# Four graph blocks in one kernel: gate products interleaved with transposes, slot bias added in its bank, scatters one fetch later, the second layer's norm three tiles back

## Chip, cores and metric

One core of one Trainium2 chip runs the whole program. The metric is the device time of one execution in microseconds (us), the median over runs; lower is better.

## What is computed

A graph with 1250 nodes, 512 features each, and 20000 edges passes through four blocks; after each block comes `x = layernorm(x + block(x))`.

```
L0:  feat = x @ W.T + b; out = sum over edges of w * feat[tar], + feat / deg
L1:  gates = softmax(x @ gate_W + gate_b); the two best of 4 experts per node
     expert: twice  h = relu(mean_neighbours(h) @ Wl + bl + h @ Wr)
     out = sum of the two chosen experts, each times its gate
L2:  h = x @ W_self.T + mean_neighbours(x) @ W_neigh.T + bias; out = layernorm(h)*gamma+beta
L3:  msg = relu(x[src] + edge_attr @ W_edge + b_edge); aggregate by dst; MLP 512-1024-512
     with layer norms and gelu, residual, norm, MLP, norm
```

## The kernel before

The engines have a program each and meet by semaphores: PE multiplies, DVE and ACT move data between PSUM banks and SBUF, POOL (GpSimd) issues the indirect DMAs and small norm arithmetic, SP issues the other DMAs. The order on each engine is the order in which its program is written, and `need(engine, semaphore, value)` is a wait that is left out where the value is not positive. The 1250 nodes are 10 tiles of 128 (`NT`), the edges 157 tiles of 128 (`RT`, `ET`). Exact f32 products are made of three passes over a high and a low part (`_hi`, `_lo`).

Front (0 to about 105 us): `build(t)` on PE multiplies two one-hot matrices of edge tile t, made by DVE (`key_onehot`, L1282, which waits until PE has used tile t-6; `lo_onehots`, L1277) and ACT (L928, L932), into adjacency blocks, and a third, `onehot_hi` (L1330, one DVE instruction for all 157 tiles, ahead of t = 2). At t = 8 DVE also computes `violations` (L1288 to L1298), a test of the edge lists that nothing on PE waits for. DVE runs two or so tiles ahead of PE where it can. Transposes (L1975) and the layer-0 product (L1960 to L1962) lie between edge tiles.

Gate (161 to 185 us): PE aggregates layer 0 (L2033 to L2036), transposes x of all ten tiles (L2045, four transposes a tile, two PSUM banks in turn, each emptied by ACT L1004, ACT L1001 makes the high part), then multiplies all ten by `gate_w`, which has 4 columns (L2050: four f32 products a tile, two passes each in the profile, so 80 in all), then begins the first expert aggregate (L2069, 20 products a tile). DVE waits for the logits at L1426 and picks two experts for each node.

Experts (to 640 us): the first expert layer is made for all nodes, the second only for the chosen (node, expert) pairs, which fill 23 `SLOTS` of 128 rows.

Slots (640 to 809 us), in slot s: PE multiplies h rows (12 products of 512 columns, L2147 to L2149), transposes the rows that slot s+2 needs (`slot_transpose`, L2113 for h and L2118 for the aggregate), and multiplies the aggregate rows (12 more). POOL fetches both row sets for the slot after that with gathers (L810, L815), then issues the scatter of the result three slots behind (L804). `slot_hi` (ACT L1057, L1060) and `slot_lo` (DVE L1590, L1593) empty the transposes. `slot_bias` (DVE L1624) adds the bias from the bank into `slot_out`, after the scatter of the slot before has landed; `slot_relu` (ACT L1088) scales it in place; then the scatter goes. `routed_hi` (ACT L1052) and `routed_lo` (DVE L1496) split the second layer's eight weights; the last three lie in the slots' start. SP reloads seven tiles of x by one DMA (L642) once ten slots are done, and three more (L650) behind the stage.

Rows back (809 to 848 us): SP loads the two scattered rows of each node (`rows_back`, L648), DVE adds, norms follow.

Layer 2 (848 to 954 us), for tile n: PE transposes x and its aggregate (L2182, L2184), ACT `x_agg2_hi` (L1132, L1133) and DVE `l2_split` (L1682, L1683) empty them, PE makes 24 products, DVE `l2_bias_stats` (L1690 to L1695) and `l2_affine` (L1701 to L1713) finish the block's norm, POOL makes the outer norm's numbers, ACT `x3_norm` (L1138) writes x, DVE `table` (L1718) adds b_edge for the table of the next block, whose edges start at 957 us.

Of the kernel before, what the change touches and what calls it, by code (L numbers as in the profile page):

```python
# [25 lines left out]
ALU = mybir.AluOpType  # L26
# [136 lines left out]
def build(nc, x, xt, src_order, dst_order, src, dst, w0, b0, gate_w, gate_b, w1, b1, w2, l2_bias, l2_gamma, l2_beta,  # L163
          edge_attr, w_edge, b_edge, eps, w3, v1, v2, out):
    ctx = ExitStack()
    with ctx:
# [384 lines left out]
        def _(sp):  # L551
# [89 lines left out]
            sp.wait_ge(second_linear_done, FREE_PLACE)  # L641
            sp.dma_start(x_nodes[:, 3:, :], x1_spill[:, 3:, :]).then_inc(x1_reloaded[0], 16)  # L642
            sp.wait_ge(second_linear_done, SLOTS)
            sp.wait_ge(slot_out_stored, 16 * SLOTS)
            for i in range(NT):
# [3 lines left out]
                if i == 1:  # L649
                    sp.dma_start(x_nodes[:, 0:3, :], x1_spill[:, 0:3, :]).then_inc(x1_reloaded[1], 16)  # L650
# [87 lines left out]
        def _(g):  # L738
# [68 lines left out]
            for s_ in range(SLOTS):  # L807
# [9 lines left out]
                if s_ >= 3:  # L817
                    slot_scatter(s_ - 3)
            for s_ in range(SLOTS - 3, SLOTS):
                slot_scatter(s_)  # L820
# [99 lines left out]
        def _(a):  # L920
# [165 lines left out]
            def slot_relu(s_):  # L1086
                a.wait_ge(slot_biased, s_ + 1)
                nc.scalar.activation(slot_out[:], slot_out[:], ACT.Relu, scale=record_gate[:, s_, 2:3]).then_inc(slot_out_ready, 1)  # L1088
# [62 lines left out]
            x3_norm(0)  # L1151
            x_agg2_hi(3)
            agg2_scaled(9)
            x3_norm(1)
            for n in range(4, NT):
                x_agg2_hi(n)
                x3_norm(n - 2)
# [98 lines left out]
        def _(v):  # L1256
# [22 lines left out]

            def key_onehot(t):  # L1280
# [41 lines left out]
            for t in range(RT + 18):  # L1322
# [297 lines left out]
            def slot_bias(s_):  # L1620
                place = v.value_load(slot_place[0:1, 1, s_:s_ + 1], min_val=0, max_val=NE - 1)
                v.wait_ge(second_linear_done, s_ + 1)
                need(v, slot_out_stored, 16 * s_)
                nc.vector.tensor_tensor(slot_out[:], psum_bank[4 + s_ % 2], bias1_second[:, bass.ds(place, 1)].rearrange("p a f -> p (a f)"),  # L1624
                                        ALU.add).then_inc(slot_biased, 1)

            for s_ in range(1, SLOTS):
                slot_lo(s_)
                if s_ == 1:
                    routed_lo(5)  # L1630
                    routed_lo(6)
                    v.wait_ge(expert_bias_first_loaded, 16 * (NE + 2))
                if s_ == 2:
                    routed_lo(7)
                if s_ == 3:
                    v.wait_ge(expert_bias_first_loaded, 16 * 2 * NE)
                slot_bias(s_ - 1)
            slot_bias(SLOTS - 1)

            def gated(n):  # L1640
                b = n % 2
                v.wait_ge(rows_back_loaded[n % 2], 16 * (n // 2 + 1))
                v.wait_ge(x1_reloaded[BACK[n] < 3], 16)
# [284 lines left out]
        def _(pe):  # L1928
# [3 lines left out]
            def build(t):  # L1932
# [16 lines left out]
                if t == 0:  # L1949
                    pe.wait_ge(hi_ready, 1)  # L1950
# [88 lines left out]
            pe.wait_ge(gate_loaded, 32)  # L2039
            for n in range(NT):  # L2040
                pe.wait_ge(layer_output_ready, n + 1)
                if n >= 2:
# [353 lines left out]
```

## Time and profile before

| | |
|---|---|
| median of 3 runs | 1488.5 us (1486.71 to 1488.7) |
| profiled execution | 1486.17 us, span 1484.4 us |
| mean granted PE clock | 0.973 |
| busy: PE, DVE, ACT, POOL | 92%, 57%, 34%, 28% of the span |
| instructions | 18607 |

The profile is one execution. Its span is 1.8 us shorter than its own device time; what lies around the span isn't in the trace. A row of the timeline names the start, the duration, the engine and line, output and inputs, and in square brackets the idle time ahead of it and what ended that. The granted clock is 1.00 where PE runs at 2.4 GHz and 0.50 where it runs at 1.2 GHz.

### The profile page before, as it was taken

What the parts mean: (1) busy time and instruction counts of PE and PEld (TensorE: products, weight loads), DVE (VectorE), ACT (ScalarE), POOL (GpSimd) and SP (SyncE); (2) the same over time, 40 slices, a digit from 0 to 9 for tenths busy, and PEclk for the clock granted to TensorE, in tenths of its full rate; (3) what the DMA queues carried; (4) which work ended last, traced back from release to release, by engine and by line L of the source; (5) the groups of instructions that cost most, each with busy time, mean ns of one, the idle gap of its engine ahead of it and who ended that gap; (6) DMA issues with size and microseconds to landing.
All of it is one profiled execution on the core that took longest, in us unless ns stands there. A gap on an engine that the chain in (4) does not pass through costs nothing.

```text
span 1484.4 us, 18607 instructions
## 1 busy us (share of the span) xinstructions
PE 1365.2 (92%) x6325; PEld 1074.6 (72%) x6325; DVE 843.4 (57%) x1457; ACT 509.7 (34%) x859; POOL 417.8 (28%) x562
## 2 busy tenths in 40 slices
PE   6889999999999999989896898499999979999996
PEld 4658787888888888868785687366666657778884
DVE  7766534423514224333223748689898856996555
ACT  7760212322222222422221522145555533322220
POOL 1001100000031000134342402388888844432111
PEclk9999899999999999999998999799999999999998
DMA  3010101122221211653433501377887751100111
GB/s 116 1 72 29 71 29 59 57 85 79 85 86 51 93 71 44 227 191 107 157 117 127 190 15 62 133 248 253 250 251 244 237 185 43 36 23 28 43 43 50
DMA packets 60815, 159.12 MB, mean 107 GB/s; under 512 B 9408, under 2 KB 9920, under 8 KB 57920
## 3 DMA queue, kind: packets, MB, share of 16 engines
q1 hardware_dynamic: 42016, 98.75, 19.2%
q0 software_dynamic: 18720, 59.30, 12.7%
q8 instruction: 51, 0.84, 0.2%
q14 instruction: 28, 0.23, 0.1%
HBM read 120.45 MB, written 37.57 MB: 106 GB/s over the span
## 4 chain that ended last, share of the span: by engine, by line
PE 56%; DVE 14%; POOL 9%; DMA 9%; issue 6%; ACT 4%; SPq 0%; DVEq 0%; POOLq 0%; ACTq 0%
PE banks L2105 12%; PE banks L2081 8%; PE banks L2083 8%; PE banks L2082 8%; PE banks L2033 3%; PE banks L2069 3%; DMA gathered<-x_table,src_index 3%; POOL gathered L854 3%; POOL gathered_more L854 3%; DMA gathered_more<-x_table,src_index 2%; PE banks L2147 2%; PE banks L2148 2%; PE banks L2149 2%; POOL edge_attr_split L845 2%; DVE banks L1766 2%
## 5 line engine op out<-in xcount | busy, mean ns | idle before, releaser
L2105 PE MATMUL banks<-h_split,adj_src_dst 128*128 128x512 f32 x800 | 182.5, 389 | 0.0
L2105 PEld LDWEIGHTS banks<-h_split,adj_src_dst 128*128 128x128 f32 x800 | 150.1, 188 | 31.0
L2081 PE MATMUL banks<-w_first,x_agg_split 128*128 128x512 f32 x400 | 156.8, 392 | 2.1 <-DVE x_agg_split L1683 1.1
L2082 PE MATMUL banks<-w_first,x_agg_split 128*128 128x512 f32 x400 | 155.7, 389 | 0.0
L2083 PE MATMUL banks<-w_first,x_agg_split 128*128 128x512 f32 x400 | 155.7, 389 | 0.0
L2081 PE MATMUL banks<-w_hi,split 128*128 128x512 f32 x312 | 127.1, 407 | 6.5 <-DVE split L1806 5.0
L2083 PE MATMUL banks<-w_hi,split 128*128 128x512 f32 x312 | 122.9, 394 | 0.0
L2082 PE MATMUL banks<-w_lo,split 128*128 128x512 f32 x312 | 122.6, 393 | 0.0
L1485 DVE TENSOR_TENSOR h_nodes<-banks,bias_first 128x512 f32<-128x512 f32 x40 | 27.7, 692 | 133.6 <-PE banks L2083 133.6
L1178 ACT ACTIVATE messages<-banks 128x512 fp32r<-128x512 f32 x118 | 70.6, 599 | 82.6 <-DVE banks L1766 81.5
L795 POOL DMA_INDIRECT slot_table<-records,slot_of x20 | 20.7, 1034 | 273.4 <-DVE place_f L1571 239.9
L2249 PE MATMUL banks<-w_edge_split,edge_attr_split 128*128 128x512 f32 x157 | 80.3, 512 | 15.2 <-POOL edge_attr_split L845 15.1
L2081 PEld LDWEIGHTS banks<-w_first,x_agg_split 128*128 128x128 f32 x400 | 75.1, 188 | 18.0 <-DVE x_agg_split L1683 1.5
L2083 PEld LDWEIGHTS banks<-w_first,x_agg_split 128*128 128x128 f32 x400 | 75.1, 188 | 15.8
L2082 PEld LDWEIGHTS banks<-w_first,x_agg_split 128*128 128x128 f32 x400 | 75.1, 188 | 15.1
L854 POOL DMA_INDIRECT gathered<-x_table,src_index x80 | 78.3, 979 | 24.7 <-issue 17.4
L1038 ACT ACTIVATE h_split<-h_nodes 128x512 fp32r<-128x512 f32 x40 | 25.3, 632 | 162.0 <-DVE h_nodes L1485 162.0
L1744 DVE SCALAR_TENSOR_TENSOR messages<-banks,messages 128x512 fp32r<-128x512 f32 x118 | 80.2, 680 | 0.4
L854 POOL DMA_INDIRECT gathered_more<-x_table,src_index x77 | 74.2, 963 | 20.7 <-issue 17.3
L2147 PE MATMUL banks<-w_routed,slot_split 128*128 x184 | 75.2, 408 | 3.1 <-DVE slot_split L1590 3.1
L2231 PE MATMUL banks<-messages,onehot_dst_r 128*128 128x512 f32 x145 | 61.7, 426 | 16.8 <-DVE messages L1744 16.4
L2081 PEld LDWEIGHTS banks<-w_hi,split 128*128 128x128 f32 x312 | 59.3, 190 | 21.3 <-DVE split L1806 8.7
(303 smaller groups left out, 2999.6 us busy)
## 6 DMA issues: line engine op xcount, KB each, us to landing
h_rows<-h_nodes SPq DMA_DIRECT2D x40, 256.0 KB, 2.0
agg_rows<-agg_nodes SPq DMA_DIRECT2D x40, 256.0 KB, 2.0
edge_attr_raw<-in_edge_attr_dram SPq DMA_DIRECT2D x40, 256.0 KB, 2.7
w_stage<-in_w_dram SPq DMA_DIRECT2D x9, 1024.0 KB, 5.1
w_routed_raw<-in_w_dram SPq DMA_DIRECT2D x8, 1024.0 KB, 6.6
w_raw<-in_w_dram SPq DMA_DIRECT2D x32, 256.0 KB, 3.7
rows_back<-slot_outputs SPq DMA_DIRECT2D x10, 512.0 KB, 3.8
x_for_residual<-x_spill SPq DMA_DIRECT2D x20, 256.0 KB, 2.6
```

The lines of the kernel that those rows point to most:

```text
L854: g.indirect_dma_start(gathered(t), None, x3_table[:, :], bass.IndirectOffsetOnAxis(ap=src_index[:, t:t + 1], axis=0)).then_inc(rows_gathe ...
L1178: nc.scalar.activation(to, psum_bank[r % 4], ACT.Relu).then_inc(message_hi, 1)
L1744: nc.vector.scalar_tensor_tensor(messages[:, at, 1], psum_bank[at], 0.0, messages[:, at, 0].bitcast(F32), ALU.max, ALU.subtract).then_inc( ...
L2033: nc.tensor.matmul(psum_bank[b], adj_dst_src[:, k, n * P:(n + 1) * P], g[:, k, :], start=k == 0 and g is g1_hi, stop=False)
L2069: last = nc.tensor.matmul(psum_bank[2 + n % 2], adj_src_dst[:, k, n * P:(n + 1) * P], g[:, k, :], start=k == 0 and g is g1_hi, stop=k == N ...
L2081: nc.tensor.matmul(out, xh[:, c], wh[:, k, :], start=start and k == 0, stop=False)
L2082: nc.tensor.matmul(out, xh[:, c], wl[:, k, :], start=False, stop=False)
L2083: last = nc.tensor.matmul(out, xl[:, c], wh[:, k, :], start=False, stop=stop and k == KT - 1)
L2105: last = nc.tensor.matmul(psum_bank[2 + m % 2], adj_src_dst[:, k, n * P:(n + 1) * P], h_split[:, half, k], start=k == 0 and half == 0, sto ...
L2147: nc.tensor.matmul(out_, slot_split[:, x, 0, c], hi, start=first and k == 0, stop=False)
L2231: nc.tensor.matmul(psum_bank[4 + w % 2], onehot_dst_r[:, r % 8, i], messages[:, r % 4, 0], start=first, stop=False)
L2249: nc.tensor.matmul(psum_bank[r % 4], edge_attr_split[:, b, 0, c], w_edge_split[:, 0], start=True, stop=False)
```

## The change

Six edits. (1) `onehot_hi` is made in two pieces, 16 tiles at t = 1 and the rest at t = 6, and `violations` moves from t = 8 to t = 44. (2) The gate products of tile n-1 stand right behind the transposes of tile n. (3) The slot bias is added in its PSUM bank; the relu reads the bank, writes `slot_out` and takes over the wait for the last scatter; the bank is free for PE after the relu and not after the bias; scatters stand four slots behind the fetches; the first two biases stand ahead of the last three weight splits on DVE. (4) The reload of seven tiles is seven DMAs of one tile, one after each slot from the tenth on; the reload of three stands two `rows_back` loads later. (5) In layer 2, x3_norm stands behind `x_agg2_hi` three tiles on, where it stood two tiles on and ahead of its neighbour for the first two; `table` stands one tile later. (6) The waits that count these follow.

```diff
@@ SP
-            sp.wait_ge(second_linear_done, FREE_PLACE)
-            sp.dma_start(x_nodes[:, 3:, :], x1_spill[:, 3:, :]).then_inc(x1_reloaded[0], 16)
+            for n in range(3, NT):
+                sp.wait_ge(second_linear_done, FREE_PLACE + n - 3)
+                sp.dma_start(x_nodes[:, n, :], x1_spill[:, n, :]).then_inc(x1_reloaded[0], 16)
...
-                if i == 1:
+                if i == 3:
                     sp.dma_start(x_nodes[:, 0:3, :], x1_spill[:, 0:3, :]).then_inc(x1_reloaded[1], 16)
@@ POOL
-                if s_ >= 3:
-                    slot_scatter(s_ - 3)
-            for s_ in range(SLOTS - 3, SLOTS):
+                if s_ >= 4:
+                    slot_scatter(s_ - 4)
+            for s_ in range(SLOTS - 4, SLOTS):
                 slot_scatter(s_)
@@ ACT
             def slot_relu(s_):
                 a.wait_ge(slot_biased, s_ + 1)
-                nc.scalar.activation(slot_out[:], slot_out[:], ACT.Relu, scale=record_gate[:, s_, 2:3]).then_inc(slot_out_ready, 1)
+                need(a, slot_out_stored, 16 * s_)
+                nc.scalar.activation(slot_out[:], psum_bank[4 + s_ % 2], ACT.Relu, scale=record_gate[:, s_, 2:3]).then_inc(slot_out_ready, 1)
...
-            x3_norm(0)
             x_agg2_hi(3)
             agg2_scaled(9)
-            x3_norm(1)
+            x3_norm(0)
             for n in range(4, NT):
                 x_agg2_hi(n)
-                x3_norm(n - 2)
+                x3_norm(n - 3)
+            x3_norm(NT - 3)
             x3_norm(NT - 2)
@@ DVE
                 if t == 1:
-                    wide = [P, ET, NT]
-                    nc.vector.tensor_tensor(onehot_hi[:], ten_neg[:].unsqueeze(1).to_broadcast(wide),
-                                            hi_neg[:].unsqueeze(2).to_broadcast(wide), ALU.is_equal).then_inc(hi_ready, 1)
-                if t == 8:
+                    hi_onehots(0, 16)
+                if t == 6:
+                    hi_onehots(16, ET)
+                if t == 44:
                     violations()
...
             def slot_bias(s_):
                 v.wait_ge(second_linear_done, s_ + 1)
-                need(v, slot_out_stored, 16 * s_)
-                nc.vector.tensor_tensor(slot_out[:], psum_bank[4 + s_ % 2], bias1_second[:, bass.ds(place, 1)].rearrange("p a f -> p (a f)"),
+                nc.vector.tensor_tensor(psum_bank[4 + s_ % 2], psum_bank[4 + s_ % 2], bias1_second[:, bass.ds(place, 1)].rearrange("p a f -> p (a f)"),
                                         ALU.add).then_inc(slot_biased, 1)
             for s_ in range(1, SLOTS):
                 slot_lo(s_)
                 if s_ == 1:
-                    routed_lo(5)
-                    routed_lo(6)
                     v.wait_ge(expert_bias_first_loaded, 16 * (NE + 2))
-                if s_ == 2:
-                    routed_lo(7)
                 if s_ == 3:
                     v.wait_ge(expert_bias_first_loaded, 16 * 2 * NE)
                 slot_bias(s_ - 1)
+                if s_ == 1:
+                    routed_lo(5)
+                    routed_lo(6)
+                if s_ == 2:
+                    routed_lo(7)
...
-                if n >= 1:
-                    table(n - 1)
+                if n >= 2:
+                    table(n - 2)
                 if n + 2 < NT:
                     l2_split(n + 2, n % 2)
                 l2_affine(n, n % 2)
+            table(NT - 2)
             table(NT - 1)
@@ PE
+            def gate_logit(n):
+                pe.wait_ge(l1_xt_ready, n + 1)
+                for k in range(KT):
+                    last = nc.tensor.matmul(psum_bank[7][:, n * NE:(n + 1) * NE], x1_t[:, n, k * P:(k + 1) * P], gate_w_sb[:, k, :],
+                                            start=k == 0, stop=k == KT - 1)
+                last.then_inc(l1_logits_done, 1)
             pe.wait_ge(gate_loaded, 32)
-            for n in range(NT):
+            for n in range(NT + 1):
...
+                if n >= 1:
+                    gate_logit(n - 1)
...
-                need(pe, slot_biased, s_ - 1)
+                need(pe, slot_out_ready, s_ - 1)
```

In the order of PE's instructions the gate stage stood as follows before; L2035 and L2036 end the layer-0 aggregate, L2069 begins the first expert aggregate, and a number behind x counts instructions of one form in a row.

```order
L2035 MATMUL banks<-g_hi,ident_r 128x512
L2036 MATMUL banks<-g_lo,ident_r 128x512
L2045 MATMUL banks<-ident,x_nodes 128x128 x40
L2050 MATMUL banks<-gate_w,x_transposed 128x4 x40
L2069 MATMUL banks<-g_hi,adj_src_dst 128x512
```

The same place of PE's program after the change (L2064 are the transposes, L2053 the gate products, L2046 and L2047 what L2035 and L2036 were):

```order
L2046 MATMUL banks<-g_hi,ident_r 128x512
L2047 MATMUL banks<-g_lo,ident_r 128x512
L2064 MATMUL banks<-ident,x_nodes 128x128 x8
L2053 MATMUL banks<-gate_w,x_transposed 128x4 x4
L2064 MATMUL banks<-ident,x_nodes 128x128 x4
L2053 MATMUL banks<-gate_w,x_transposed 128x4 x4
...
L2064 MATMUL banks<-ident,x_nodes 128x128 x4
L2053 MATMUL banks<-gate_w,x_transposed 128x4 x8
L2084 MATMUL banks<-g_hi,adj_src_dst 128x512
```

The same 40 transposes and 40 products are issued, four products behind every four transposes from the second tile on.

DVE at the start of the slots before: L1590 and L1593 are `slot_lo` of slot 1 and, below, of slot 2, L1496 the weight splits 5 and 6, L1621 the read of the expert's number, L1624 `slot_bias(0)`.

```order
L1590 SCALAR_TENSOR_TENSOR slot_split<-banks,slot_split 128x512
L1593 TENSOR_TENSOR slot_split<-banks,slot_split 128x512
L1496 TENSOR_TENSOR w_routed_153<-w_routed_raw_163,w_routed_153 128x2048
L1496 TENSOR_TENSOR w_routed_152<-w_routed_raw_161,w_routed_152 128x2048
L1621 TENSOR_LOAD slot_place
L1621 ISA x2
L1624 ISA
L1624 TENSOR_TENSOR slot_out<-banks,bias_second 128x512
L1590 SCALAR_TENSOR_TENSOR slot_split<-banks,slot_split 128x512
```

And after (L1597 and L1600 are `slot_lo`, L1503 the splits, L1630 `slot_bias(0)`):

```order
L1597 SCALAR_TENSOR_TENSOR slot_split<-banks,slot_split 128x512
L1600 TENSOR_TENSOR slot_split<-banks,slot_split 128x512
L1628 TENSOR_LOAD slot_place
L1628 ISA x2
L1630 ISA
L1630 TENSOR_TENSOR banks<-banks,bias_second 128x512
L1503 TENSOR_TENSOR w_routed_153<-w_routed_raw_163,w_routed_153 128x2048
L1503 TENSOR_TENSOR w_routed_152<-w_routed_raw_161,w_routed_152 128x2048
L1597 SCALAR_TENSOR_TENSOR slot_split<-banks,slot_split 128x512
```

The bias has moved ahead of both splits, and its result stays in the bank.

ACT in layer 2 before: L1126 scales an aggregate, L1132 and L1133 are `x_agg2_hi`, L1138 is `x3_norm`, of tiles 0, 1 and 2 in these rows.

```order
L1133 CAST x_agg_split_0_179<-banks 128x512
L1126 ACTIVATE agg_nodes<-banks,deg_inv 128x512
L1138 ACTIVATE x_nodes<-z_183,outer_shift,outer_rstd 128x512
L1132 CAST x_agg_split_1_180<-banks 128x512
L1133 CAST x_agg_split_1_180<-banks 128x512
L1126 ACTIVATE agg_nodes<-banks,deg_inv 128x512
L1138 ACTIVATE x_nodes<-z_183,outer_shift,outer_rstd 128x512
L1132 CAST x_agg_split_0_179<-banks 128x512
L1133 CAST x_agg_split_0_179<-banks 128x512
L1138 ACTIVATE x_nodes<-z_183,outer_shift,outer_rstd 128x512
```

And after (L1134 and L1135 are `x_agg2_hi`, L1140 is `x3_norm`, of tiles 0 and 1):

```order
L1135 CAST x_agg_split_0_179<-banks 128x512
L1128 ACTIVATE agg_nodes<-banks,deg_inv 128x512
L1134 CAST x_agg_split_1_180<-banks 128x512
L1135 CAST x_agg_split_1_180<-banks 128x512
L1128 ACTIVATE agg_nodes<-banks,deg_inv 128x512
L1140 ACTIVATE x_nodes<-z_183,outer_shift,outer_rstd 128x512
L1134 CAST x_agg_split_0_179<-banks 128x512
L1135 CAST x_agg_split_0_179<-banks 128x512
L1140 ACTIVATE x_nodes<-z_183,outer_shift,outer_rstd 128x512
```

Each norm now stands behind the casts of one tile more.

## Rows read from the trace of the kernel before

**Rows 1.** Timeline, front: start, duration, engine, line, output, inputs, [idle, releaser]

```profile
10.47 0.23 DVE L1288 CAST dst_f<-dst_int 128x160 f32<-128x160 int32 x1
12.27 0.81 DVE L1298 TENSOR_REDUCE violation_sums<-violations 128x1 f32<-128x640 f32 x1
...
20.23 0.38 PE L1944 MATMUL banks<-onehot_key,onehot_lo 128*128 128x240 bf16 x2 [0.47 <-DVE onehot_key L1282]
24.41 0.59 ACT L946 CAST adj_dst_src<-banks 128x512 fp32r<-128x512 f32 x1 [1.37 <-PE banks L1975]
...
34.21 0.69 DVE L1319 CAST adj_dst_src<-banks 128x512 fp32r<-128x512 f32 x1 [2.53 <-PE banks L1975]
```

**Rows 2.** Timeline of PE, gate stage

```profile
169.21 0.63 PE L2045 MATMUL banks<-ident,x_nodes 128*128 128x128 f32 x4 [0.38 <-ACT x_transposed L1004]
...
170.69 13.96 PE L2050 MATMUL banks<-gate_w,x_transposed 128*128 128x4 f32 x80
184.50 0.77 PE L2069 MATMUL banks<-g_hi,adj_src_dst 128*128 128x512 f32 x1
```

**Rows 3.** Windows, gate stage: window, length, busy of each engine (instructions), PE clock, DMA, GB/s

```profile
168.00:170.00 2.00, 1.25 (x8) 0.83 (x8) 2.00 (x5) 2.00 (x6) 0.00 (x0) 1.00 0.06 23
172.00:174.00 2.00, 2.00 (x20) 2.00 (x19) 0.39 (x1) 0.09 (x1) 0.00 (x0) 1.00 0.47 66
...
176.00:178.00 2.00, 2.00 (x11) 2.00 (x11) 0.00 (x0) 0.00 (x0) 0.00 (x0) 0.50 0.31 131
```

**Rows 4.** Timeline, start of the slots and two free-running ones

```profile
655.40 1.00 POOL L804 DMA_INDIRECT slot_outputs<-slot_out,slot_records  x1 [10.01 <-ACT slot_out L1088]
656.59 0.49 PE L2147 MATMUL banks<-w_routed,slot_split 128*128 x1 [3.07 <-DVE slot_split L1590]
...
678.35 0.60 PE L2113 MATMUL banks<-ident,slot_gathered 128*128 128x128 f32 x4
...
684.69 0.60 PE L2113 MATMUL banks<-ident,slot_gathered 128*128 128x128 f32 x4
```

**Rows 5.** Chain that ended last, slots: start, length, what (the late fetches)

```profile
657.97 5.35 DMA slot_gathered<-agg_rows,slot_records
...
737.57 5.04 DMA slot_gathered<-agg_rows,slot_records
...
778.34 4.60 DMA slot_gathered<-agg_rows,slot_records
```

**Rows 6.** Timeline of ACT, PE, POOL and SP queue, at the reload of x

```profile
714.05 0.33 SPq L642 DMA_DIRECT2D x_nodes<-x_spill  x1
...
716.27 0.72 ACT L1088 ACTIVATE slot_out<-slot_out,slot_records 128x512 f32<-128x512 f32 x1 [1.58 <-DVE slot_out L1624]
716.58 0.60 PE L2113 MATMUL banks<-ident,slot_gathered 128*128 128x128 f32 x4
717.27 1.00 POOL L804 DMA_INDIRECT slot_outputs<-slot_out,slot_records  x1 [2.86 <-ACT slot_out L1088]
...
720.50 1.12 PE L2118 MATMUL banks<-ident,slot_gathered 128*128 128x128 f32 x4 [3.31 <-DMA slot_gathered<-agg_rows,slot_records]
...
727.94 0.60 PE L2113 MATMUL banks<-ident,slot_gathered 128*128 128x128 f32 x4
```

**Rows 7.** DMA issues, 640 to 812 us: count, median us to landing

```profile
slot_outputs<-slot_out,slot_records POOLq DMA_INDIRECT x23, 2.7
...
slot_gathered<-agg_rows,slot_records POOLq DMA_INDIRECT x20, 3.5
```

**Rows 8.** Timeline of ACT and DVE, layer 2

```profile
902.19 0.69 DVE L1718 TENSOR_TENSOR table_rows<-x_nodes,b_edge 128x512 f32<-128x512 f32 x1 [0.55 <-ACT x_nodes L1138]
903.15 0.69 DVE L1682 TENSOR_TENSOR x_agg_split<-banks,x_agg_split 128x512 fp32r<-128x512 f32 x1 [0.27 <-ACT x_agg_split L1133]
...
953.54 0.89 DVE L1718 TENSOR_TENSOR table_rows<-x_nodes,b_edge 128x512 f32<-128x512 f32 x1 [2.18 <-ACT x_nodes L1138]
```

**Rows 9.** Windows, one tile of layer 2 (columns as in rows 3)

```profile
912.50:920.23 7.73, 6.56 (x32) 5.26 (x32) 6.41 (x12) 1.77 (x3) 1.80 (x6) 1.00 0.18 68
```

More of the change, by code:

```diff
@@ L1278, in lo_onehots, with hi_onehots @@
                                         lo_f32[:, 4 * group:4 * group + 4].unsqueeze(2).to_broadcast(wide), ALU.is_equal).then_inc(lo_ready_dve, 1)
+            def hi_onehots(lo, hi):
+                wide = [P, hi - lo, NT]
+                nc.vector.tensor_tensor(onehot_hi[:, lo:hi], ten_neg[:].unsqueeze(1).to_broadcast(wide),
+                                        hi_neg[:, lo:hi].unsqueeze(2).to_broadcast(wide), ALU.is_equal).then_inc(hi_ready, 1)
             def key_onehot(t):
@@ L1642, in gated @@
                 v.wait_ge(rows_back_loaded[n % 2], 16 * (n // 2 + 1))
-                v.wait_ge(x1_reloaded[BACK[n] < 3], 16)
+                if BACK[n] < 3:
+                    v.wait_ge(x1_reloaded[1], 16)
+                else:
+                    v.wait_ge(x1_reloaded[0], 16 * (NT - 3))
                 need(v, layer_output_ready, n - 1, N_L1)
@@ L1948, in build @@
                         last.then_inc(block_done, 1)
-                if t == 0:
-                    pe.wait_ge(hi_ready, 1)
+                if t in (0, 16):
+                    pe.wait_ge(hi_ready, 1 if t == 0 else 2)
                 nc.tensor.matmul(psum_bank[7][:, 0:NT], onehot_lo[:, t % 16], onehot_hi[:, t], start=t == 0, stop=t == RT - 1).then_inc(onehots_used, 1)
@@ L2036, in _ @@
                 nc.tensor.matmul(psum_bank[b], ident_r[:], g1_lo[:, n, :], start=False, stop=True).then_inc(aggregated, 1)
-            pe.wait_ge(gate_loaded, 32)
-            for n in range(NT):
-                pe.wait_ge(layer_output_ready, n + 1)
-                if n >= 2:
-                    pe.wait_ge(l1_xt_ready, n - 1)
-                for k in range(KT):
-                    last = nc.tensor.transpose(psum_bank[n % 2][:, P * k:P * (k + 1)], x_nodes[:, n, k * P:(k + 1) * P], ident[:])
-                last.then_inc(node_rows_transposed, 1)
-            for n in range(NT):
+            def gate_logit(n):
                 pe.wait_ge(l1_xt_ready, n + 1)
@@ L2052, in _ @@
                 last.then_inc(l1_logits_done, 1)
+            pe.wait_ge(gate_loaded, 32)
+            for n in range(NT + 1):
+                if n < NT:
+                    pe.wait_ge(layer_output_ready, n + 1)
+                    if n >= 2:
+                        pe.wait_ge(l1_xt_ready, n - 1)
+                    for k in range(KT):
+                        last = nc.tensor.transpose(psum_bank[n % 2][:, P * k:P * (k + 1)], x_nodes[:, n, k * P:(k + 1) * P], ident[:])
+                    last.then_inc(node_rows_transposed, 1)
+                if n >= 1:
+                    gate_logit(n - 1)
             def l1_agg_transpose(n):
```

## The prediction, made before the changed kernel ran

> **What bounds the kernel now.** I read the page first: PE is busy 92% of the span, so most of the time PE itself is the bound and only its waits and its cold stretches can be won. Then I went through the chain of work that ended last, the list of waits and the timelines of the places that the diff touches. The reader should look for two things: a PE row with an idle time in brackets, and a window whose PE clock is 0.50, where full "busy" hides half speed.
>
> In the front, DVE works without a gap from 5 to 20 us and PE waits 0.47 for its keys at 20.23. ACT has 1.37 to spare at 24.41, and DVE waits 2.53 for PE ahead of L1319 at 34.21 [rows 1]. In the gate stage PE transposes four blocks a tile and then idles 0.38 for ACT's copy; behind the transposes 80 gate passes take 13.96 us [rows 2]. The windows say why it is so long: 20 passes in 2 us at clock 1.00, 11 in 2 us at clock 0.50 [rows 3]. In the slots a free PE needs 6.34 us a slot (678.35 to 684.69) [rows 4], but POOL waits 10.01 ahead of its first scatter and PE 3.07 behind DVE [rows 4]; the fetches behind such a scatter are late four times (the chain holds landings of 5.35, 5.04, 5.17 and 4.60 where 3.5 is the median) [rows 5, 7], and once more at the reload of x, where PE waits 3.31 [rows 6]. In layer 2 a tile takes 7.73, though PE is busy 6.56 of them and DVE 6.41 [rows 9]: DVE waits 0.55 and 0.27 for ACT, which does the norm first and the casts behind it [rows 8].
>
> **The change part by part.** The sum is made against the profiled execution, 1486.2 us, 2.3 under the median of the runs.
>
> *Front.* Moving `violations` away takes 2.6 us (10.47 to 12.27 + 0.81) out of DVE's early stretch [rows 1]. The gain isn't 2.6: key_onehot waits for PE to have used the tile six back, so DVE can't run on, and PE at tiles 4 and 8 waits as much for ACT's one-hots. From the PE rows at its warm speed I place its arrival behind the wait of 20.23 at about 19.3, 0.9 earlier. ACT's 1.37 of idle covers that [rows 1]. At t = 44 the 2.6 us fall into the 2.53 that DVE waits at L1319 [rows 1]: nothing; if that cover were gone, up to 2.6. The split of `onehot_hi` costs one more instruction and lets PE's tile 0 go earlier, but ACT's first group holds tile 4 as before: nothing. Front: −0.9, between 0 and −1.7.
>
> *Gate.* Before, a tile of transposes costs 1.0 us, which is ACT's two operations (L1001 and L1004) and not PE's 0.63. After, PE has 0.42 of transposes (0.63 less the tail of the last one, which the next instruction overlaps) and 8 passes of the rate at full clock, 8 × 0.091 = 0.73 a tile (20 to 22 in 2 us) [rows 2, 3]: 1.15 us, a little over ACT's 1.0, so PE becomes the bound of the loop. Two tiles are transposed by 162.7 and eight follow at 1.15 with the ten products between: last products done at about 173.8, where L2069 starts at 184.50 now [rows 2]: −10.7. The first aggregate tile then runs warm: the first product at 184.50 shows 0.77 where a warm one in the slots shows 0.49, and some eight of them come at 0.427 apart where warm ones come at 0.2275, so −1.6 [rows 2, 4]. Nothing else is late by then: features, weights and high parts of x are made by 172.4, and DVE's choice of experts moves along with the logits. Gate: −12.3.
>
> That rests on the clock. In the rows, transposes alone, with a third of PE idle, held 1.00 for 9 us (the window at 168 is one of them), and gate products alone, which began at 170.69, had lost it by 176 [rows 2, 3]. The mix has no idle time in it. If the clock fell in it near 166.5, the rest would cost 2.3 a tile, the aggregate would start at 180.6 and cold: −3.9. That is the other bound.
>
> The Trainium skill ("TensorE: Matmul & The Clock Gate", Part 4: PE-mode transpose) says that the full clock doesn't engage for transposes, which aren't counted as busy PE. By it the mixed loop has little that holds the clock, and the gate term would be the −3.9. The trace disagrees for the transposes as this kernel issues them: their windows read 1.00 [rows 3].
>
> I take −12.3; the fall of the clock is rival A.
>
> *Start of the slots.* `slot_bias(0)` no longer stands behind two weight splits of 2.29 each, so relu(0) is done some 3 us earlier, and above all POOL no longer holds the fetch for slot 4 behind scatter(0): the 10.01 of waiting is in front of a gather that could have gone at about 650.3 [rows 4]. The fetch for slot 4 then lands near 657 and not 5.35 after 657.97 [rows 5]. PE starts the half product at 654.45 (DVE's `slot_lo` right behind its splits) and not 656.59 [rows 4], then neither waits at the transposes nor falls to clock 0.50 for 12 products (664 to 669, 0.427 a piece and not 0.2275). The end of that slot comes at 660.8 and not 669.4: −8.6. Bound below: −4, if only the 2.1 and half of the cold stretch go.
>
> *Reload.* One DMA of 1792 KB, issued at 714.05, met the aggregate's gather. From transposes to transposes 11.36 us passed (716.58 to 727.94) where 6.34 is free: 5.0 [rows 4, 6]. Seven pieces of 256 KB meet seven gathers for a seventh of the time each, and the gather now has slack: −5.0, with a bound of −2 if each piece leaves 0.4 us of wait.
>
> *One fetch later.* Before, POOL scatters 0.69 behind the transposes (717.27 against 716.58), then fetches h and the aggregate: the second lands 3.5 after an issue 3.3 behind the transposes, 6.8, where the next ones want it at 6.8: no slack [rows 6, 7]. So the three late landings at 737.57 to 778.34 each went straight into PE's time: 1.5 + 1.7 + 1.1 over the median, less a little, 4.0 [rows 5, 7]. After, both gathers go first; the aggregate lands 1.5 + 3.5 = 5.0 behind the transposes, with over 1.4 us of slack: −4.0, with a bound of 0 if they come late for another reason.
> The price is a new wait: relu(s) needs scatter(s-1) landed. The scatter goes 2.8 behind the transposes and lands 2.7 later, at 5.5 [rows 7]; the relu is wanted at 6.1 (its 716.27 is 0.3 ahead of transposes that come every 6.34) [rows 4, 6]. So it waits for nothing up to a landing of 3.3. Behind it on ACT stands `slot_hi`, which PE's next half product wants, so each us beyond that, less what the half product still hides, is PE's. The move of bias and relu to the bank costs nothing: DVE's instruction keeps its length, and both engines are idle most of the stage.
>
> *Layer 2.* With the norm three tiles back, the casts are ready when DVE comes to them, and the table is of a tile long normed. The 0.55 and the 0.27 go, with their two short issue gaps 0.86 a tile: 7.73 to 6.87, DVE-bound; PE with 24 × 0.2275 + 0.88 = 6.34 stays under it [rows 8, 9]. The first two tiles gain 1.1 together, five gain 0.86 each, and the last two, which have no casts, 0.55 each. The table of tile 8 falls into DVE's wait of 2.18 ahead of the last one at 953.54, which comes at 947.0 [rows 8]: −6.5. Bounds: 0 if something else paces the loop, −7.
>
> **Sum:** 0.9 + 12.3 + 8.6 + 5.0 + 4.0 + 6.5 = 37.3, so 1448.9 for a profiled execution, and with the 2.3 between it and the median **1451 us**. All six are in places where PE's or DVE's chain ends last now, and none covers another, so they add.
>
> **The rivals.**
> A. The clock falls in the mixed gate loop. For it: products alone lose it. Against it: transposes alone don't, and the mix leaves PE no gap [rows 2, 3]. It gives back 8.4: 1460. Chance 0.16. The rule of the Trainium skill's page "TensorE: Matmul & The Clock Gate" leads to this one.
> B. The slots keep half of their waits, because late landings come from traffic and not from the order on POOL, or because each of the seven reload pieces costs some. For it: 4.60 to 5.35 us where nothing was reloaded [rows 5]. Against it: a slack of 1.4 takes nearly all of that. It gives back 8.8 of 17.6: 1460. Chance 0.2.
> C. Layer 2 is held by something else once the norm is moved, such as PE's 6.56 of 7.73 [rows 9]: 1457. Chance 0.05. A and B together, 1468, are in their chances by 0.03.
> D. Slower than before. ACT's new wait stands ahead of `slot_hi`. It decides from a landing of 3.3 us on; to turn a gain of 37 into a loss over 20 slots it must cost 2 us a slot, so scatters that land 5.3 or later in every slot, against a median of 2.7 with gathers beside them [rows 7]. It would give 1492. Chance 0.03.
> E. The changes do nothing where they are, because PE is 92% busy. Against it: each removed wait is in a row with PE or the chain on it. Chance 0.02.
>
> **How the numbers follow.** My forecast has 0.54, with its own range of 1446 to 1455. The other cases lie mostly above, so the range of 8 in 10 goes from 1445 to 1462, which takes in A, B and C alone. A difference under 0.2%, 3 us, can't be told from none here. Faster than that 0.95, within it 0.02, slower 0.03.
>
> **What would show it.** Front: L1319 of tile 44 no later, PE's wait at 20.23 earlier by a us. Gate: transposes and gate products alternating at 1.15 a tile, windows of 1.00, L2069's successor at about 173. Slots: 23 slots at 6.34 with no clock of 0.50 but at the start, POOL's wait ahead of the gathers gone, and ACT's relu released by DVE and not by the DMA. Layer 2: z every 6.87 us and no ACT wait on DVE. I am wrong if windows of 0.50 stand in the gate loop, if PE rows in the slots name `slot_gathered` or `slot_split` as releaser more than once or twice, or if DVE still waits for ACT in layer 2.

## The result and the profile after

| | before | changed |
|---|---|---|
| median | 1487.6 us (4 runs) | 1464.0 us (1461.16 to 1466.99, 4 runs) |
| ratio to before | | 0.9845, interval 0.9828 to 0.9862 |
| profiled execution | 1486.17 us | 1464.98 us |
| span | 1484.4 us | 1463.3 us |

The change wins 23.6 us where 37 were forecast, and 1464.0 lies above the range of 1445 to 1462. Cut at the same events in both traces, the stages took (us):

| from, to | before | changed | difference | forecast |
|---|---|---|---|---|
| start, first transposes of the gate stage | 161.72 | 163.65 | +1.9 | −0.9 |
| to the first expert product | 76.31 | 73.54 | −2.8 | −12.3 |
| to the first slot product | 401.58 | 401.60 | 0.0 | 0 |
| to the first rows_back | 169.20 | 151.65 | −17.5 | −17.6 |
| to the last table | 144.73 | 138.51 | −6.2 | −6.5 |
| to the end of the span | 530.86 | 534.35 | +3.5 | 0 |

"The first expert product" is the first one by `w_first` (L2081 before), behind the first aggregates. In these two traces slots and layer 2 came out to within 0.3 (more traces correct that for the slots, below). The gate stage gave a quarter of its term. Here is its timeline in the changed kernel (PE; L2064 transposes, L2053 gate products, L2084 the first aggregate product), against [rows 2]:

```profile
163.65 1.04 PE L2064 MATMUL banks<-ident,x_nodes 128*128 128x128 f32 x8
165.00 1.05 PE L2053 MATMUL banks<-gate_w,x_transposed 128*128 128x4 f32 x8 [0.32 <-ACT x_transposed L1005]
165.92 0.63 PE L2064 MATMUL banks<-ident,x_nodes 128*128 128x128 f32 x4
166.39 0.95 PE L2053 MATMUL banks<-gate_w,x_transposed 128*128 128x4 f32 x8
...
170.40 1.71 PE L2053 MATMUL banks<-gate_w,x_transposed 128*128 128x4 f32 x8
171.97 1.09 PE L2064 MATMUL banks<-ident,x_nodes 128*128 128x128 f32 x4
...
180.22 3.41 PE L2053 MATMUL banks<-gate_w,x_transposed 128*128 128x4 f32 x16
183.49 0.77 PE L2084 MATMUL banks<-g_hi,adj_src_dst 128*128 128x512 f32 x1
```

And its windows (columns as in [rows 3]):

```profile
166.00:168.00 2.00, 2.00 (x21) 2.00 (x20) 2.00 (x4) 1.64 (x4) 1.85 (x7) 1.00 0.00 0
168.00:170.00 2.00, 2.00 (x20) 2.00 (x20) 1.97 (x5) 1.82 (x4) 0.03 (x2) 1.00 0.62 252
170.00:172.00 2.00, 2.00 (x13) 2.00 (x11) 1.92 (x5) 1.44 (x3) 0.00 (x0) 0.51 0.03 10
...
178.00:180.00 2.00, 2.00 (x10) 2.00 (x11) 0.69 (x1) 1.10 (x2) 0.00 (x0) 0.50 0.00 0
```

Look first at the pairs of rows. At 165.92 a tile of transposes and one of products follow each other every 1.28 us without a gap: PE is the bound of the loop, as forecast, though at 1.28 and not at 1.15. From 170 on the same pair takes 2.45, the windows read 0.50, which is 1.2 GHz, and the last products end 20 us after the first transposes. A busy column of 2.00 in every window says nothing of this; the clock column does.

The slots, in a stretch of ACT, PE and POOL, against [rows 6]:

```profile
690.00 0.95 POOL L816 DMA_INDIRECT slot_gathered<-agg_rows,slot_records  x1 [0.31 <-issue]
691.25 1.00 POOL L805 DMA_INDIRECT slot_outputs<-slot_out,slot_records  x1 [0.30 <-issue]
694.40 0.69 ACT L1090 ACTIVATE slot_out<-banks,slot_records 128x512 f32<-128x512 f32 x1 [2.09 <-DMA slot_outputs<-slot_out,slot_records]
...
700.53 0.60 PE L2128 MATMUL banks<-ident,slot_gathered 128*128 128x128 f32 x4
703.92 1.00 POOL L805 DMA_INDIRECT slot_outputs<-slot_out,slot_records  x1 [0.30 <-issue]
706.86 0.60 PE L2128 MATMUL banks<-ident,slot_gathered 128*128 128x128 f32 x4
```

PE's transposes come every 6.33, POOL issues both gathers ahead of the scatter, and the relu does wait for the scatter of the slot before (19 times, 48.1 us in all by the list of waits), but PE doesn't. In all the stage there are three waits of PE, all short: 0.38 and 1.14 for the fetch at 648 to 650, and 0.45 at 730, behind a scatter that landed in 4.92. The scatter goes 3.39 behind the transposes (703.92 against 700.53).

Layer 2, DVE, one tile, and its window (from one start of `l2_affine`'s z to the next), against [rows 8, 9]:

```profile
895.92 0.69 DVE L1728 TENSOR_TENSOR table_rows<-x_nodes,b_edge 128x512 f32<-128x512 f32 x1
896.53 0.68 DVE L1692 TENSOR_TENSOR x_agg_split<-banks,x_agg_split 128x512 fp32r<-128x512 f32 x1
...
928.95 0.89 DVE L1728 TENSOR_TENSOR table_rows<-x_nodes,b_edge 128x512 f32<-128x512 f32 x1 [1.96 <-ACT x_nodes L1140]
```

```profile
897.81:904.56 6.75, 6.75 (x36) 5.63 (x34) 6.25 (x13) 1.89 (x3) 2.20 (x6) 1.00 0.20 77
```

In the steady tiles neither table nor split has a bracket any more, a tile takes 6.75 and not 7.73, and of the tables only the last still waits.

In the front, what was taken from DVE came back as a wait (DVE, then PE), against [rows 1]:

```profile
14.23 0.77 DVE L1289 TENSOR_SCALAR onehot_key<-iota_nodes,key_f 128x480 bf16<-128x480 f16 x2 [1.87 <-PE banks L1962]
...
34.09 0.69 DVE L1326 CAST adj_dst_src<-banks 128x512 fp32r<-128x512 f32 x1
```

```profile
13.62 0.56 PE L1955 MATMUL banks<-onehot_key,onehot_lo 128*128 128x400 bf16 x2 [2.00 <-ACT onehot_lo L933]
...
20.12 0.38 PE L1955 MATMUL banks<-onehot_key,onehot_lo 128*128 128x240 bf16 x2 [0.47 <-DVE onehot_key L1289]
```

PE's wait at tile 8 is now released by ACT's one-hots, DVE waits 1.87 for PE to free a key buffer, and the tile that came at 20.23 comes at 20.12. At 34 the moved test fills DVE's wait exactly (34.21 became 34.09). The +1.9 of the stage arises later: at 72 us the clock was low in this execution, and not in the one of the kernel before. The same window in the changed kernel:

```profile
72.00:74.00 2.00, 2.00 (x10) 1.44 (x9) 1.21 (x5) 1.61 (x5) 0.00 (x0) 0.50 0.00 0
```

and in the kernel before:

```profile
72.00:74.00 2.00, 2.00 (x20) 1.58 (x19) 1.33 (x6) 1.95 (x5) 0.00 (x0) 1.00 0.04 8
```

In both, PE had stood idle for over three quarters of 68 to 70 us. The changed kernel's second trace, below, has 1.00 in this window, and its first transposes come at 161.48: the fall isn't the kernel's.

### The profile page after: what moved, and what is told of

It is laid out like the page before. It is cut to its first block, busy times and chain, and to the rows that moved or that the text cites. A ratio compares the mean times of both kernels' runs of the same rounds, so it can differ in the third digit from the quotient of the medians.

```text
span 1463.3 us, 18614 instructions
## 1 busy us (share of the span) xinstructions
PE 1361.9 (93%) x6325; PEld 1076.2 (74%) x6325; DVE 841.9 (58%) x1458; ACT 510.0 (35%) x859; POOL 422.8 (29%) x562
## 3 DMA queue, kind: packets, MB, share of 16 engines
q1 hardware_dynamic: 42880, 98.76, 19.3%
## 4 chain that ended last, share of the span: by engine, by line
PE 61%; DVE 14%; POOL 10%; DMA 6%; issue 5%; ACT 3%; SPq 0%; DVEq 0%; POOLq 0%; ACTq 0%
PE banks L2120 12%; PE banks L2096 8%; PE banks L2098 8%; PE banks L2097 8%; PE banks L2044 3%; PE banks L2084 3%; POOL gathered_more L855 3%; POOL gathered L855 3%; PE banks L2162 3%; PE banks L2164 3%; PE banks L2163 3%; DMA gathered<-x_table,src_index 2%; POOL edge_attr_split L846 2%; DMA gathered_more<-x_table,src_index 2%; PE banks L1955 2%
## 5 line engine op out<-in xcount | busy, mean ns | idle before, releaser
L2264 PE MATMUL banks<-w_edge_split,edge_attr_split 128*128 128x512 f32 x157 | 79.7, 508 | 13.8 <-POOL edge_attr_split L846 13.6
L811 POOL DMA_INDIRECT slot_gathered<-h_rows,slot_records x23 | 24.0, 1043 | 231.2 <-DMA h_rows<-h_nodes 136.1
```

The costliest lines, as they stand in the source:

```text
L2264: nc.tensor.matmul(psum_bank[r % 4], edge_attr_split[:, b, 0, c], w_edge_split[:, 0], start=True, stop=False)
```

## The experiments

Theory 1: the mixed loop loses the clock whenever it runs, so the gate edit is worth 3 us. Theory 2: only the profiled execution lost it, and something else swallowed the rest. All runs are timed beside the kernel before, and the stage lengths are from one trace each.

**The gate edit alone.** The kernel before with the diff's `gate_logit` part and nothing else.

> The kernel before with the gate edit alone (the products of tile n-1 behind the transposes of tile n). Theory 1, the clock falls in the mixed loop each time: about 3 us are gained (2 to 4.5), windows of clock 0.50 stand before the last transposes, and L2069's first product comes 2 to 4 us earlier than 184.5. Theory 2, the profile of the changed kernel caught a fall that most executions don't have: 9 to 12 us are gained and the loop's windows read 1.00.

Measured: 1486.0 us, ratio 0.9992 (0.9978 to 1.0005); the window at 174 to 176 reads 0.50; first transposes to first expert product 73.50 against 76.31. The trace shows what theory 1 expects; the median alone doesn't tell the gain from none.

**Everything but the gate edit** (the diff is shortened).

```diff
+            for n in range(NT):
                 pe.wait_ge(l1_xt_ready, n + 1)
                 for k in range(KT):
...
-            for n in range(NT + 1):
...
-                if n >= 1:
-                    gate_logit(n - 1)
```

> The changed kernel with the gate edit undone and all the rest kept. Theory 1 (gate edit worth 3): 20 to 22 us faster than the kernel before, some 3 slower than the changed one. Theory 2 (gate edit worth 9 or more in most executions): only 12 to 15 us faster than before. Either way the gate products alone run at clock 0.50 from about 174 on.

Measured: 1468.6 us, ratio 0.9881 (0.9863 to 0.99), stage 76.26. That is 19 us faster than before, a little under theory 1's 20 to 22 and far from theory 2's 12 to 15. So the edit is worth 2.7 to 2.8 us by these traces and 1.5 to 4.5 by the medians, in either neighbourhood. Theory 1 stands.

**The slot edits and the reload in pieces alone**, on the kernel before.

> The kernel before with the slot edits (bias in the bank, order on DVE, scatters one fetch later) and the reload in pieces. If the slots' term was right: 17 to 18 us faster, slots 6.34 us apart. If the gain in the changed kernel's slots came in part from what is ahead of them (their start shifted against traffic), 10 to 14. A loss anywhere behind 809 us would show as less than 17.

Measured: 1474.6 us, ratio 0.9921 (0.9906 to 0.9936); slot stage 154.36. That is 14.8 less than the profile of before, and 13.5 less than the mean of 167.8 in the three other traces whose slots are as before; the medians differ by 12.9. It is the second of the two cases expected, 10 to 14. The scatters landed late every 20 us here, and PE waited each time. From the chain of this kernel:

```profile
705.03 4.92 DMA slot_outputs<-slot_out,slot_records
724.73 5.51 DMA slot_outputs<-slot_out,slot_records
745.08 5.40 DMA slot_outputs<-slot_out,slot_records
```

and its PE rows behind them:

```profile
712.18 0.49 PE L2152 MATMUL banks<-w_routed,slot_split 128*128 x1 [0.44 <-DVE slot_split L1592]
...
732.48 0.49 PE L2152 MATMUL banks<-w_routed,slot_split 128*128 x1 [1.02 <-DVE slot_split L1592]
752.71 0.49 PE L2152 MATMUL banks<-w_routed,slot_split 128*128 x1 [0.90 <-DVE slot_split L1592]
```

Landing less wait is 4.48, 4.49 and 4.50: the price of rival D, which the forecast began at 3.3, begins at 4.5 and grows one for one. And the usual landing has changed too. The list of DMA issues of this kernel, 640 to 812 us, against [rows 7]:

```profile
slot_outputs<-slot_out,slot_records POOLq DMA_INDIRECT x23, 3.1
```

In the six kernels whose scatters stand three slots behind, the median is 2.7; in the ten with the later scatters that have a median on this list it is 3.1 to 3.2 (the changed kernel's first trace has none). Right behind the gathers a scatter lands some 0.4 later.

**Layer 2 alone.**

> The kernel before with the norm and table of layer 2 moved, nothing else. The term says 6.2 to 6.5 us faster with the table of tile 9 at about 947. Rival: the edges behind it are paced by something that doesn't start earlier, or their clock suffers, and 3 us or less arrive at the end.

Measured: 1482.1 us, ratio 0.9963 (0.995 to 0.9975), rows_back to the last table 138.23 against 144.73: −6.5 in the trace, −5.4 in the median. The term holds. The same trace is a warning for single stages: its gate stage, which is that of the kernel before, took 79.53, where the eight other traces that have it so took 76.25 to 76.31. The clock fell sooner behind the first gate product (173.02; the window at 174 reads 0.54) and still read 0.50 at 192.

**The front alone.**

> The kernel before with the front edit alone (high one-hots in two pieces, the test of the edge lists at t = 44). By the trace of the changed kernel the 2.6 us taken out of DVE come back as a wait of 1.9 for PE, and PE's edge tiles move by 0.1 to 0.5 us: 0 to 0.5 faster, not to be told from none. By the prediction's term 0.9, at most 1.7. A loss of 1 to 3 would say that the edit itself makes the clock fall at 70 to 76 us, which the changed kernel's profile shows and that of before does not; if falls there are of the execution and not of the edit, this run shows none or one without regard to it.

Measured: 1486.8 us, ratio 0.9991 (0.9979 to 1.0004), first transposes at 161.78 (before 161.72), and the clock whole at 72. The kernel with only the gate edit, whose front is that of before, lost it there and came at 163.85. So the fall at 70 is of the execution. What the edit is worth these runs don't tell: the nine traces with it begin the gate stage at 161.25 to 163.65, mean 162.3, the eight without it at 161.72 to 164.16, mean 163.0. The rows at 20 and 34 us show 0.1. Nor is the fall at 70 all of the spread: two traces with 1.00 at 72 begin at 163.10 and 164.06.

**The slot edits with the one big reload.** As the slots' kernel, with the reload left as before.

> The kernel before with the slot edits but the reload of x as one DMA of 1792 KB. By the terms: 8.6 and 4.0 are gained here and the 5.0 of the reload stay with the one big DMA, so 12 to 13 in the stage from the first slot product to rows_back. Rival: the reload's 5.0 were due to the order on POOL too (a gather with no slack behind it), and this kernel gains the whole 15 to 17.

Measured: 1479.2 us, ratio 0.9944 (0.9929 to 0.9958), stage 158.09, 11.1 less than the profile of before, where 12 to 13 were expected. The reload was expected to cost what it cost before, and it does, but by another way. POOL, ACT and PE at the reload:

```profile
708.06 1.00 POOL L804 DMA_INDIRECT slot_outputs<-slot_out,slot_records  x1 [0.30 <-issue]
...
716.67 0.69 ACT L1089 ACTIVATE slot_out<-banks,slot_records 128x512 f32<-128x512 f32 x1 [7.54 <-DMA slot_outputs<-slot_out,slot_records]
...
718.82 0.50 PE L2148 MATMUL banks<-w_routed,slot_split 128*128 x1 [4.04 <-DVE slot_split L1591]
```

The gather had slack and cost nothing; the scatter, whose median in this kernel is 3.1, took 8.52 by the chain, the relu waited 7.54 in front of `slot_hi`, and PE 4.04. Again 8.52 − 4.04 = 4.5. With scatters late in the fetch, a big DMA beside them hits the new wait.

**The pieces alone.** Only SP's part and DVE's matching waits.

> The kernel before with the reload of x in seven pieces, nothing else. If pieces are harmless whatever the order on POOL: 5 us less from the first slot product to rows_back (169 to 164). If gathers without slack are pushed by each piece: 0 to 3 less, with several PE waits for slot_gathered between 714 and 760.

Measured: 1484.2 us, ratio 0.9984 (0.9968 to 1.0), stage 164.89; the median alone is 1.3 under that of before, hardly to be told from none. By the list of waits PE waited seven times for `slot_gathered<-agg_rows`, 7.9 us in all, five of them from 719 on: without slack behind the gathers the pieces still push them. The edit gains 3.3 to 4.3 in the stage here (against the mean of the four old traces, 168.2, and the profile of before) and 3.7 beside the other slot edits (158.09 less 154.36). By these traces it is worth the same with either order on POOL; as two traces of one kernel differ by 2.7 in this stage (below), no more can be said.

**DVE's order alone**, and **bank and later scatter without it.**

```diff
-                    routed_lo(5)
-                    routed_lo(6)
...
                 slot_bias(s_ - 1)
+                if s_ == 1:
+                    routed_lo(5)
+                    routed_lo(6)
```

> The kernel before with slot_bias(0) and (1) ahead of the last three weight splits on DVE, scatters still three slots behind and the bias still into slot_out. If the start's wait comes from the order on DVE: 7 to 9 less in the slot stage, POOL's first scatter at about 651 and no clock of 0.50 at 662 to 670. If it comes from POOL's order: 2 to 3 less.

Measured: 1482.7 us, ratio 0.9973 (0.9957 to 0.9988), stage 164.27, 4.9 less than the profile of before: between the two cases expected.

> The kernel before with the bias in its bank and scatters a fetch later, DVE's order and the one big reload as before. By the terms: 6 of the 8.6 of the start and the 4.0 of the late fetches are gained; at the reload the relu now waits for a scatter that lands late, 4 us on PE as in the run with both slot edits, no better than before there. So 9 to 10 less in the slot stage; 4 or less would mean that the start needs the order on DVE as well.

Measured: 1482.4 us, ratio 0.9963 (0.9946 to 0.9979), stage 162.24, 7.0 less, where 9 to 10 were expected. The first has POOL's scatter at 652.03 and no clock of 0.50 at 662, but PE waits six times for agg_rows; the second has hardly a wait for a gather (1.0 us in all), but 2.77 for DVE at 657.5 and 3.69 at the reload. With both it is 11.1 less: each does for the slots' start what the other doesn't, one the wait for DVE and one the wait for the fetch.

**Where gate products keep the clock.** Three versions of the changed kernel move them. In the first they leave the transposing loop; one tile's stands behind every second pair (high and low) of 512-column products in the first two aggregate tiles:

```diff
                     for g in (g1_hi, g1_lo):
                         ...
+                    if n < 2 and (n * NT + k) % 2 == 1:
+                        gate_logit(0 + (n * NT + k) // 2)
```

> The changed kernel with the gate products taken out of the transposing loop and put among the 512-column products of the first two aggregate tiles, the products of one tile behind every second pair. If it is the share of 512-column work that holds the clock, the stretch reads 1.00 throughout, 80 passes cost 7.3 us, and it is 4 to 6 faster than the changed kernel (about 1459). If gate products pull the clock down in any company, it is no faster, and windows of 0.50 stand between 175 and 190.

Measured: 1465.9 us, ratio 0.9867 (0.9849 to 0.9885). The clock held through all the products, yet the stage took 76.11. One of its windows, and the row that lost it again (PE):

```profile
178.00:180.00 2.00, 2.00 (x14) 1.80 (x13) 0.00 (x0) 0.00 (x0) 0.00 (x0) 1.00 0.00 0
```

```profile
191.95 1.12 PE L2071 MATMUL banks<-ident,agg_nodes 128*128 128x128 f32 x4 [3.46 <-ACT agg_nodes L1032]
```

ACT stands at the exponential of the logits, which are complete only at 188, with the split of `w_first` and the scaling of the first aggregate queued behind it. PE idles 3.46 and the clock falls in that idle time. In the second version four tiles' products stay in the loop, behind tiles 2, 4, 6 and 8.

> As the last, but the products of four tiles stay in the transposing loop, one tile's behind every second tile's transposes, where PE idles 0.38 a tile for ACT; six are among the aggregate's products. With the clock held: 7 to 9 faster than the changed kernel. If the loop with fewer gate products loses the clock as well, windows of 0.50 begin before 173 and it is no better than the kernel with all products in the aggregate.

Measured: 1462.1 us, ratio 0.9832 (0.9817 to 0.9847), stage 70.87, PE still waits 2.44 for ACT, so of the 7 to 9 expected against the changed kernel only some 2 arrive. The third brings the other six into the first twelve pairs.

> As the kernel with gate products in both places, but the six tiles' products in the aggregate end after twelve pairs and not after eighteen, so that ACT's exponential of the logits isn't late for the scaling of the first aggregate (there PE waited 2.44). With the clock held as before: 1.5 to 2.5 us faster than that kernel, no wait at the first aggregate's transposes, about 1460. If denser gate products (one tile's per two pairs) lose the clock, it gains nothing.

Measured: 1458.8 us, ratio 0.9809 (0.9784 to 0.9834), stage 66.63, 9.7 less than before, clock 1.00 from 116 to 782. One window of its transposing loop, where PE is busy 1.90 of 2.00:

```profile
168.00:170.00 2.00, 1.90 (x18) 1.69 (x17) 2.00 (x5) 2.00 (x5) 0.00 (x0) 1.00 0.37 150
```

PE's first rows of the aggregate there:

```profile
172.50 0.95 PE L2053 MATMUL banks<-gate_w,x_transposed 128*128 128x4 f32 x8
174.33 0.95 PE L2053 MATMUL banks<-gate_w,x_transposed 128*128 128x4 f32 x8
...
186.18 0.60 PE L2073 MATMUL banks<-ident,agg_nodes 128*128 128x128 f32 x4
```

No bracket stands at 186.18. So far the changed kernel itself hadn't been measured beside these placements. Three more kernels ran together on one: the changed kernel again, this third version again, and a new one.

> The changed kernel once more, on the same chip as the next two. If the fall of the clock in the mixed loop is the kernel's: windows of 0.50 from about 170 on in this trace too, first aggregate product at 181 to 185, 23 us faster than before. If it was of that one execution: the loop's windows read 1.00 and the product comes at 174 to 176.

Measured: 1465.9 us (1465.15 to 1467.53), ratio 0.9857 (0.9836 to 0.9878); the clock fell at 167.6 and the stage took 73.54 again. The same window as above:

```profile
168.00:170.00 2.00, 2.00 (x12) 2.00 (x11) 1.75 (x3) 1.27 (x3) 0.00 (x0) 0.50 0.00 0
```

Its slots took 154.35, against 151.65 in the first trace of the same kernel.

> The kernel with the gate products of four tiles in the transposing loop and of six among the first twelve pairs of the aggregate, again. Clock 1.00 from 160 to 200; 5 us faster than the changed kernel (4 to 8), measured beside it.

Measured: 1459.8 us (1456.98 to 1460.79), ratio 0.9814 (0.9793 to 0.9834), stage 66.64: 6.1 us under the changed kernel beside it, with no overlap of their runs. Last, four neighbouring tiles and not every second one:

```diff
-                if n in (2, 4, 6, 8):
-                    gate_logit(n // 2 - 1)
+                if 2 <= n <= 5:
+                    gate_logit(n - 2)
```

> As the last, but the four tiles' products in the transposing loop stand behind four neighbouring tiles and not behind every second one. If a dense stretch of five or six us is enough to lose the clock, windows of 0.50 follow at 168 to 172 and 2 to 5 us are lost against the last. If it takes the whole mixed loop, this one keeps 1.00 and loses 0.3 to 1 only, because the dense tiles take 1.28 us where ACT's pace is 1.0.

Measured: 1459.0 us, ratio 0.9803 (0.9781 to 0.9824), stage 67.59. Its windows:

```profile
168.00:170.00 2.00, 2.00 (x21) 2.00 (x21) 2.00 (x5) 1.82 (x5) 0.00 (x0) 0.99 0.65 262
170.00:172.00 2.00, 2.00 (x10) 1.64 (x10) 2.00 (x4) 1.31 (x4) 0.00 (x0) 0.50 0.00 0
...
176.00:178.00 2.00, 2.00 (x15) 1.77 (x14) 0.00 (x0) 0.00 (x0) 0.00 (x0) 1.00 0.88 233
```

Even four dense tiles lost it, from 170 on; the aggregate's products brought it back by 176. It cost 1 us in the stage, where 2 to 5 were expected of a fall, and the median can't show it.

## Why the prediction was wrong

**Gate, −12.3 forecast, −2.8 measured.** This is the step that failed: "the mix leaves PE no gap", taken as a reason that the clock holds. The rows it rested on showed that transposes alone hold the clock and that products alone lose it. From that I concluded that filling the gaps between transposes could only help. The runs show otherwise: transposes alone, with PE idle a third of the time, kept 1.00 in all ten traces that have them so; transposes with a tile's products behind every one lost it in four of four (twice the changed kernel, the gate edit alone, the dense four); the same products behind every second tile, or among 512-column products, kept it (three traces and five). The busy share doesn't tell the two apart: the loop that lost the clock was busy 2.00 of 2.00 us, those that kept it 1.25 and 1.90. Which property of the mix decides wasn't tried and stays open. Rival A, with a chance of 0.16, had the event and nearly the size: 3.9 against the 2.8 of the traces, since a pair takes 1.28 warm and 2.45 at 0.50, and not 1.15 and 2.3. By that 1.28 the −12.3 was too large by about 1 us (an estimate, eight tiles at 0.13) even with the clock held; the best placement gave −9.7.

The rule of the Trainium skill ("TensorE: Matmul & The Clock Gate", Part 4: PE-mode transpose) says that the full clock doesn't engage for transposes. By it the loss was to be expected. The traces agree in part only: the transposing loops of [rows 3] and of the run without the gate edit read 1.00 for 9 us, though the clock was at that level when they began, so whether transposes could raise it no run here shows. What the runs show is that the same transposes lose the clock once gate products stand between all of them.

**Front, −0.9 forecast, −0.1 in the rows.** The term put PE's arrival at about 19.3, 0.9 earlier; it forgot that ACT's one-hots hold tile 8 to 13.6 in any case, and 1.87 of the 2.6 came back as DVE's wait for PE. The moved test cost nothing, as forecast. The starts of the gate stage scatter by too much to say more.

**Slots, −17.6 forecast, −17.5 by the first pair of profiles, −14.6 over all.** The four traces with the old slots took 169.20, 167.66, 167.55 and 168.28, mean 168.2; the nine with the new ones 151.65 to 155.23, mean 153.6. Order, slack and reload each showed its mechanism, but the sum of terms was 3 too large, and the −17.5 of the first pair was luck: it set the longest old trace against the shortest new one. The step that missed is "So it waits for nothing up to a landing of 3.3", with the landing of 2.7 taken over from the old order. The scatter goes 3.39 behind the transposes and not 2.8, it lands in 3.1 to 3.2 and not 2.7, and so the relu does wait, 19 times, where the forecast had it released by DVE. PE has more room behind the relu than forecast and pays only what a landing is over 4.5; but a few scatters of every trace land at 4.8 to 5.7. That cost 2.4 us in three slots of the run above, and 0.4 to 2.4 in the nine traces, 1.2 in the mean. Another 1.0 of the 3 is the profile of before, over the mean of its kind. The rest wasn't traced. Rival D was real, only small.

**Layer 2, −6.5 forecast, −6.1 over all.** The eight traces without the edit took 144.5 in the mean, the nine with it 138.4. Mechanism and size came as forecast: the waits for ACT are gone, and a tile takes 6.75 where 6.87 was forecast.

**The rest, 0 forecast, +3.5 in the profile.** From the last table to the end, the trace of before took 530.86; the sixteen other executions traced here, none of which changes this part, took 532.1 to 535.4. The profile against which the sum was made was two to three us quicker there than usual, so this is no loss of the change. In medians the account closes without it: 9.5 missing at the gate, 3 in the slots and 0.8 in the front make 13.3, and the miss is 1464.0 − 1451 = 13.0.

## What to carry to other kernels

To fill PE's idle time brings its full worth only if the mix keeps the clock: put products of few columns among 512-column ones, where these runs kept 2.4 GHz, and read the granted clock of the mix before its share of busy time. Before a wait is moved, see which transfer it will be queued behind next, and how long that transfer takes in its new place: the one big reload made the moved wait cost PE 4.04 us in one slot, and the moved scatters land 0.4 later. And a stage length from one execution is good to one to three microseconds here; a sum of many terms wants a second trace, of both kernels.

## What the hardware showed beyond this

Single DMAs of the slots come late every 20 us or so, with either order on POOL: landings of 5.0, 5.2 and 4.6 at 737.6, 757.0 and 778.3 before, 4.9, 5.5 and 5.4 at 705, 725 and 745 in the slots' kernel, where the medians are 2.7 for scatters and 3.5 for gathers before, 3.1 and 3.5 there. What comes every 20 us wasn't tried. And the clock's falls are partly of the execution: with PE idle for 1.4 to 1.6 of 2 us at 68 to 70, the changed kernel's first trace and the gate edit alone had 0.50 at 72, the changed kernel's second trace, the kernel before and the front edit alone 1.00.
